# A token embedding and its normalizations as one pipelined block, and two normalizations in a row as one pass

## What was changed

The embedding and the first two normalizations become one block. The ids come in four transfers of 1024 tokens to all 128 partitions, and each of four groups of eight tiles goes through one-hot, product, copy, centring, square, root and scaling on its own. Row 0 of the token table is unused by the reference's embedding (token 0 counts as zero); it now holds the position rows, and row 0 of the one-hot matrix holds the flags, so one product a tile does both. Two normalizations in a row become one: the second mean is zero, and the second variance follows from the first, so one root of the first variance with a changed scale and epsilon gives the product of both factors. Where the result of the first normalization alone is also needed (after the first attention), a second root gives it. Removed lines of the old embedding are left out here.

```diff
--- before.py
+++ after.py
-def embed(m, tokens, token_W, pe_rows, iota):
...
+def embed(m, a, X):
     nc, tag = m.nc, m.stage("embed")
+    GROUP_T, GROUPS = BANK // D, NT * D // BANK
+    WIDE = GROUP_T * P
     with ExitStack() as c:
+        ids = m.sbuf(tag + "_ids", [P, N], I32, c)
+        onehot = m.sbuf(tag + "_onehot", [P, N], F32, c)
+        table = m.sbuf(tag + "_table", [VOCAB, 2 * D], F32, c)
+        marks, raw = m.sbuf(tag + "_marks", [P, 2], F32, c), m.sbuf(tag + "_raw", [1, N], I32, c)
+        is_sep, is_pad = (m.sbuf(tag + n, [1, S], F32, c) for n in ("_is_sep", "_is_pad"))
+        square, affine = m.sbuf(tag + "_square", [P, NT * D], F32, c), m.sbuf(tag + "_affine", [P, 2 * D], F32, c)
+        stat, eps_col = m.sbuf(tag + "_stat", [P, 4 * NT], F32, c), m.sbuf(tag + "_eps", [P, 1], F32, c)
+        sums, means, var, root = (stat[:, k * NT:(k + 1) * NT] for k in range(4))
+        raw_in, col_in, ident_in, loaded, affine_in, marked, hot, summed, kept, centred, squared, spread, rooted, step = (
+            m.sem(tag + n) for n in ("_raw_in _col_in _ident_in _loaded _affine_in _marked _hot _summed _kept _centred _squared _spread _rooted "
+                                     "_step").split())
+        ids_in = [m.sem(f"{tag}_ids_in{k}") for k in range(GROUPS)]
         block = c.enter_context(nc.Block())
+        ids_dram = a["tokens"].rearrange("s b -> (s b)")
+        columns = lambda g: slice(g * WIDE, (g + 1) * WIDE)
+        of_group = lambda t, g: t[:, g * BANK:(g + 1) * BANK].rearrange("p (t c) -> p t c", c=D)
+        of_tiles = lambda t, g: t[:, g * GROUP_T:(g + 1) * GROUP_T]
+        shape = [P, GROUP_T, D]
         @block.sync
         def _(sp):
+            sp.dma_start(marks[:], a["marks"]).then_inc(col_in, 16)
+            sp.dma_start(ids[:, columns(0)], ids_dram[columns(0)].partition_broadcast(P)).then_inc(ids_in[0], 16)
+            sp.dma_start(table[:], a["table"]).then_inc(loaded, 16)
+            sp.dma_start(raw[:], ids_dram.rearrange("(o n) -> o n", o=1)).then_inc(raw_in, 16)
+            for g in range(1, GROUPS):
+                sp.dma_start(ids[:, columns(g)], ids_dram[columns(g)].partition_broadcast(P)).then_inc(ids_in[g], 16)
+            sp.dma_start(m.ident[:], a["ident"]).then_inc(ident_in, 16)
+            for k, name in enumerate(("ln_gamma", "ln_beta")):
+                sp.dma_start(affine[:, k * D:(k + 1) * D], a[name].partition_broadcast(P)).then_inc(affine_in, 16)
+        @block.tensor
+        def _(pe):
+            pe.wait_ge(loaded, 16)
+            for t in range(NT):
+                g, j = t // GROUP_T, t % GROUP_T
+                if j == 0:
+                    pe.wait_ge(hot, g + 1)
+                last = nc.tensor.matmul(m.bank(g)[:, j * D:(j + 1) * D], onehot[:, t * P:(t + 1) * P], table[:, t // TPB * D:(t // TPB + 1) * D], start=True,
+                                        stop=True)
+                if j == GROUP_T - 1:
+                    last.then_inc(summed, 1)
+        @block.scalar
+        def _(act):
+            for g in range(GROUPS + 1):
+                if g < GROUPS:
+                    act.wait_ge(summed, g + 1)
+                    nc.scalar.activation(m.H[:, g * BANK:(g + 1) * BANK], m.bank(g), ACT.Copy).then_inc(kept, 1)
+                    act.wait_ge(centred, g + 1)
+                    nc.scalar.activation(square[:, g * BANK:(g + 1) * BANK], X[:, g * BANK:(g + 1) * BANK], ACT.Square).then_inc(squared, 1)
+                    act.wait_ge(spread, g + 1)
+                    nc.scalar.activation(of_tiles(root, g), of_tiles(var, g), ACT.Sqrt, bias=eps_col[:, 0:1],
+                                         scale=(1 + LN_EPS) / D).then_inc(rooted, 1)
         @block.vector
         def _(dve):
+            n = 0
+            def done(instruction):
+                nonlocal n
+                n += 1
+                instruction.then_inc(step, 1)
+                dve.wait_ge(step, n)
+            def finish(g):
+                dve.wait_ge(rooted, g + 1)
+                done(nc.vector.reciprocal(of_tiles(root, g), of_tiles(root, g)))
+                done(nc.vector.tensor_tensor(of_group(X, g), of_group(X, g), bcast(of_tiles(root, g), shape, 2), ALU.mult))
+                dve.wait_ge(affine_in, 32)
+                done(nc.vector.tensor_tensor(of_group(X, g), of_group(X, g), bcast(affine[:, 0:D], shape, 1), ALU.mult))
+                done(nc.vector.tensor_tensor(of_group(X, g), of_group(X, g), bcast(affine[:, D:2 * D], shape, 1), ALU.add))
+            dve.wait_ge(col_in, 16)
+            for g in range(GROUPS):
+                dve.wait_ge(ids_in[g], 16)
+                if g == 2:
+                    dve.wait_ge(raw_in, 16)
+                    nc.vector.tensor_scalar(is_sep[:], raw[:, 0:S], float(SEP_ID), None, ALU.is_equal).then_inc(marked, 1)
+                    nc.vector.tensor_scalar(is_pad[:], raw[:, S:N], float(PAD_ID), None, ALU.is_equal).then_inc(marked, 1)
+                    dve.wait_ge(marked, 2)
+                    nc.vector.tensor_tensor(is_sep[:], is_sep[:], is_pad[:], ALU.mult).then_inc(marked, 1)
+                    dve.wait_ge(ids_in[3], 16)
+                    dve.wait_ge(marked, 3)
+                    nc.vector.tensor_scalar(ids[0:1, S:N], is_sep[:], 1.0, -1.0, ALU.mult, ALU.add).then_inc(marked, 1)
+                    dve.wait_ge(marked, 4)
+                if g < 2:
+                    nc.vector.tensor_scalar(onehot[:, columns(g)], ids[:, columns(g)], marks[:, 0:1], marks[:, 1:2], ALU.is_equal,
+                                            ALU.max).then_inc(hot, 1)
+                else:
+                    nc.vector.tensor_scalar(onehot[:, columns(g)], ids[:, columns(g)], marks[:, 0:1], None, ALU.is_equal).then_inc(hot, 1)
+            done(nc.vector.memset(eps_col[:], LN_EPS * LN_EPS))
+            dve.wait_ge(ident_in, 16)
+            nc.vector.tensor_copy(m.ident_r[:], m.ident[:])
+            for g in range(GROUPS):
+                dve.wait_ge(kept, g + 1)
+                done(nc.vector.tensor_reduce(of_tiles(sums, g), of_group(m.H, g), axis=AX.X, op=ALU.add))
+                done(nc.vector.tensor_scalar(of_tiles(means, g), of_tiles(sums, g), 1.0 / D, None, ALU.mult))
+                nc.vector.tensor_tensor(of_group(X, g), of_group(m.H, g), bcast(of_tiles(means, g), shape, 2), ALU.subtract).then_inc(centred, 1)
+                if g:
+                    finish(g - 1)
+                dve.wait_ge(squared, g + 1)
+                nc.vector.tensor_reduce(of_tiles(var, g), of_group(square, g), axis=AX.X, op=ALU.add).then_inc(spread, 1)
+            finish(GROUPS - 1)
+def normalize_twice(m, src, dst, eps, eps_again, gamma=None, beta=None, once=None):
+    nc, tag = m.nc, m.stage("norm")
+    with ExitStack() as c:
+        square = m.sbuf(tag + "_square", [P, NT * D], F32, c)
+        stat = m.sbuf(tag + "_stat", [P, 5 * NT], F32, c)
+        affine = m.sbuf(tag + "_affine", [P, 2 * D], F32, c)
+        eps_col = m.sbuf(tag + "_eps", [P, 2], F32, c)
+        sums, means, var, root, root_once = (stat[:, k * NT:(k + 1) * NT] for k in range(5))
+        step, loaded = m.sem(tag + "_step"), m.sem(tag + "_loaded")
+        centred, squared, rooted = (m.sem(tag + n) for n in ("_centred", "_squared", "_rooted"))
+        block = c.enter_context(nc.Block())
+        shape = [P, NT, D]
+        loads = [(k, v) for k, v in enumerate((gamma, beta)) if v is not None]
+        halves = [slice(k * NT * D // 2, (k + 1) * NT * D // 2) for k in range(2)]
+        in_half = lambda t, k: t[:, halves[k]].rearrange("p (t c) -> p t c", c=D)
+        of_half = lambda t, k: bcast(t[:, k * NT // 2:(k + 1) * NT // 2], [P, NT // 2, D], 2)
+        @block.sync
+        def _(sp):
+            for k, v in loads:
+                sp.dma_start(affine[:, k * D:(k + 1) * D], v.partition_broadcast(P)).then_inc(loaded, 16)
+        @block.scalar
+        def _(act):
+            for k in range(2):
+                act.wait_ge(centred, k + 1)
+                nc.scalar.activation(square[:, halves[k]], dst[:, halves[k]], ACT.Square).then_inc(squared, 1)
+            act.wait_ge(step, 5)
+            nc.scalar.activation(root, var, ACT.Sqrt, bias=eps_col[:, 0:1], scale=(1 + eps_again) / D).then_inc(rooted, 1)
+            if once is not None:
+                nc.scalar.activation(root_once, var, ACT.Sqrt, bias=eps_col[:, 1:2], scale=1.0 / D).then_inc(rooted, 1)
+        @block.vector
+        def _(dve):
+            n = 0
+            def done(instruction):
+                nonlocal n
+                n += 1
+                instruction.then_inc(step, 1)
+                dve.wait_ge(step, n)
+            done(nc.vector.tensor_reduce(sums, tiles(src), axis=AX.X, op=ALU.add))
+            done(nc.vector.tensor_scalar(means, sums, 1.0 / D, None, ALU.mult))
+            for k in range(2):
+                nc.vector.tensor_tensor(in_half(dst, k), in_half(src, k), of_half(means, k), ALU.subtract).then_inc(centred, 1)
```

(54 more changed lines are left out.)

## The program it belongs to

```python
def embed(sequence, token_W, pe):            # sequence (2, 2048), 0 <= token < 128
    tok = token_W[sequence] * (sequence != 0)[..., None]
    # walking along the first axis (2 steps): a PAD that follows a SEP is skipped and
    # gets no position row; any other token gets row pe[0] or pe[1]
    return tok + where(skip, 0, pe[step - pads])

def layernorm(x, eps):  return (x - mean(x)) / sqrt(var(x) + eps)
def rmsnorm(x, w):      return x * rsqrt(mean(x * x) + 1e-6) * w

h  = embed(...)
x  = layernorm(layernorm(h, 1e-5), 1e-5) * ln_gamma + ln_beta   # into attention 1 (relative)
h  = h + attention1(x)
n  = layernorm(h, 1e-5)
n  = n + attention2(rmsnorm(n, ln1_w))                          # causal
h  = n + experts(rmsnorm(n', ln2_w))
h  = layernorm(h) ; h = h + attention3(...)                     # wide
x  = layernorm(layernorm(h, 1e-5), 1e-5) * gamma + beta         # into the last experts
```

## Where the time went without the edit

| | before |
|---|---|
| median of 3 runs | 2987.33 us (2986.82 to 2992.53) |
| profiled execution | 2985.76 us, span 2984.0 us |
| granted TensorE clock, mean | 0.946 |
| TensorE (PE) busy | 2553.8 us (86% of the span) |
| VectorE (DVE) busy | 1854.2 us (62%) |
| ScalarE (ACT) busy | 1308.9 us (44%) |
| GpSimd (POOL) busy | 448.2 us (15%) |

### Its profile

How to read it: one execution, slowest core, us unless ns; L and a number is a source line. 1 busy time by engine, 2 the same in 40 slices (tenths; PEclk the granted TensorE clock), 3 DMA queues, 4 the chain that set the end, 5 groups by cost and what they waited for, 6 DMA issues and landing times. The chain is left out here.

```text
span 2984.0 us, 44686 instructions
## 1 busy us (share of the span) xinstructions
PE 2553.8 (86%) x16776; PEld 1466.0 (49%) x16776; DVE 1854.2 (62%) x3645; ACT 1308.9 (44%) x2520; POOL 448.2 (15%) x1172
## 2 busy tenths in 40 slices
PE   5678898898988578875876999999999999999567
PEld 4345566666665334434444555555555555555343
DVE  3645555555553578865775666666666666666444
ACT  0213444444444146662332555555555555555434
POOL 0233333333333212221000000000000000000000
PEclk9999999999999579996995999999999999999779
DMA  0370331132300232200000000000000000000000
GB/s 30 124 155 6 51 51 24 28 51 51 51 1 1 47 45 33 33 1 26 1 1 9 1 1 1 1 1 1 1 1 1 1 1 1 1 1 1 1 18 13
DMA packets 25405, 64.64 MB, mean 22 GB/s; under 512 B 12905, under 2 KB 13868, under 8 KB 20044
## 3 DMA queue, kind: packets, MB, share of 16 engines
q1 hardware_dynamic: 25196, 61.79, 10.6%
HBM read 30.13 MB, written 9.44 MB: 13 GB/s over the span
## 5 line engine op out<-in xcount | busy, mean ns | idle before, releaser
L1132 DVE TENSOR_REDUCE wide_part<-psum 128x1 f32<-128x512 f32 x1024 | 656.9, 683 | 104.6 <-PE psum L1115 99.0
L432 ACT ACTIVATE wide_probs<-psum 128x512 f32<-128x512 f32 x1024 | 528.6, 604 | 399.1 <-PE psum L1127 373.5
L399 PE MATMUL psum<-wide_probs,X 128*64 128x512 f32 x2048 | 495.7, 605 | 0.0
L959 DVE TENSOR_REDUCE relative_part<-psum 128x1 f32<-128x512 f32 x360 | 233.0, 686 | 119.0 <-PE psum L931 61.0
L1115 PE MATMUL psum<-XH,wide_QH 64*128 64x512 f32 x1024 | 240.8, 463 | 28.8 <-DVE wide_part L1132 28.1
L399 PEld LDWEIGHTS psum<-wide_probs,X 128*64 128x64 f32 x2048 | 124.2, 136 | 230.0 <-issue 148.8
L530 POOL TENSOR_TENSOR H<-H,wide_scaled 128x256 f32<-128x256 f32 x64 | 47.0, 734 | 1181.5 <-DVE wide_scaled L471 1181.5
L1123 PE MATMUL psum<-wide_QH,XH 64*128 64x512 f32 x512 | 201.4, 393 | 0.0
L1122 PE MATMUL psum<-wide_QH,XH 64*128 64x512 f32 x512 | 201.4, 393 | 0.0
L1126 PE MATMUL psum<-wide_QH,XL 64*128 64x512 f32 x512 | 200.7, 392 | 0.0
L1127 PE MATMUL psum<-wide_QH,XL 64*128 64x512 f32 x512 | 200.5, 392 | 0.0
(11 more groups left out here) (308 smaller groups left out, 5157.3 us busy)
## 6 DMA issues: line engine op xcount, KB each, us to landing
rel_L<-turned SPq DMA_DIRECT2D x32, 512.0 KB, 12.1
turned<-rconst_staged SPq DMA_DIRECT2D x32, 256.0 KB, 2.4
rel_Q<-rel_R SPq DMA_DIRECT2D x48, 128.0 KB, 5.5
rel_K<-rel_R SPq DMA_DIRECT2D x48, 128.0 KB, 6.3
causal_Q<-turned SPq DMA_DIRECT2D x42, 128.0 KB, 5.3
causal_K<-turned SPq DMA_DIRECT2D x18, 128.0 KB, 6.3
ids<-tokens_dram SPq DMA_DIRECT2D x1, 2048.0 KB
rconst_turn<-rel_turn_dram SPq DMA_DIRECT2D x1, 2048.0 KB, 10.5
```

The costliest lines, as they stand in the source:

```text
L399: last = nc.tensor.matmul(m.bank(O_BANK)[g * W:(g + 1) * W, seen:], ops.values_of(i.g, i.y * GROUP + r), probs[(i.cycle * GROUP + r) % AHE ...
L432: nc.scalar.activation(probs[n % AHEAD][:, seen:], m.bank(S0 + n % SBANKS)[:, seen:], ACT.Exp).then_inc(exp_done, 1)
L959: return nc.vector.tensor_reduce(out, bank, axis=AX.X, op=ALU.max)
L1132: ops.maximum = lambda i, r, bank, out: nc.vector.tensor_reduce(out, bank, axis=AX.X, op=ALU.max)
```

## Timing with the edit

New time over old: 0.9783, so faster.

The kernel takes 2924.54 us (median of 4 runs, 2922.9 to 2925.69) against 2987.65 us before, measured beside it: a ratio of 0.9783, 95% interval 0.9772 to 0.9795, or 63 us less. The forecast of 2922 us, with a range of 2909 to 2934, holds it.

The account below looks back on a forecast made before the run. The prediction took the front and two later pairs of normalizations as stretches everything else waits for; 50 + 4.4 + 10.9 = 65 us saved, so 2987.3 - 65 = 2922 us, range 2909 to 2934.

Parts of the forecast that it names:

- the front: Embedding and its two normalizations: VectorE ends near 39 us instead of 88.5, 50 us saved.
- later pairs: Two later pairs of normalizations: the first saves 4.4 us, the last 10.9 us as its second pass goes whole.
- The normalizing chain: In the front, expected last: VectorE free near 17, four groups of about 5.2 us, a last finish of 2, end near 39.
- 0.62 us a product: TensorE in the front: the 32 products left take about 20 us from near 6 us and end near 26.
- one way to a slower kernel: After the front, granted clock 0.5 instead of 1.00: up to 140 us added, about 3060 us; chance of slower 0.03.

## Afterwards

### Why the prediction was right

The main cause of the measured 63 us is the front (embedding and first two normalizations), which ends 48.7 us earlier: the first transfer of the next stage goes out at 40.29 us instead of 88.97. The forecast had 50. With the new front alone, and both later pairs of normalizations as before, the kernel took 2939.04 us, a ratio of 0.9827 (0.9813 to 0.9842) to the kernel before measured beside it; the whole change has 0.9783. Its span was 15.1 us longer than that of the whole change, and the two later pairs account for 14.9 of it.

**Where the front's 48.7 us come from.** The products end 38.1 us earlier (23.3 instead of 61.4). Of that, 16.1 are the earlier start (5.8 instead of 21.9, since the first products no longer wait for every transfer and for the flags). Another 25.4 are the products themselves (39.5 to 14.1), and 3.4 go back to a wait between the two halves, for the one-hot matrix that holds the flags. From the last product to VectorE's end it is 39.8 - 23.3 = 16.5 us instead of 88.5 - 61.4 = 27.1, which gives the other 10.6. That is the second pass, though in the new front it can't be told apart from the grouping. With one unsplit joint pass behind the products it can: 16.2 us from the last product to VectorE's end, 10.9 less than before, and the second pass of before took 10.5 us (73.41 to the final scaling at 83.88), after a block change of 0.5. No run tried the earlier start alone, or the joint pass alone; their shares are read from the rows.

**The normalizing chain is last, not the products.** Forecast, and right: products end at 23.3 and VectorE at 39.8. The forecast had VectorE free near 17 (measured 17.04), 5.2 us a group (5.48, the first 4.41), a last finish of 2 (2.4) and the end near 39 (39.8). The 17 was partly luck. It let the ids come 3 us earlier, but the flags began 2.1 us earlier than the old one-hot matrix (9.40 instead of 11.48); that only the last half of the one-hot matrix stands in this chain (1.42 us instead of 2.35) made up for it.

**Not forecast: normalizing in groups is worth nothing here.** With one unsplit joint pass behind the products the kernel took 2925.24 us, and the next stage's first transfer went out at 40.42. VectorE can't start on the groups before its own flags and one-hot matrices are done, at about 17 us. From then the groups, each a row of handovers with ScalarE, take it 22.8 us to 39.8; the unsplit pass starts at 24.6 and takes 15.3. The two end together.

**Mis-sized: 0.62 us a product, so products "near 26".** They ended at 23.3: at 0.44 us each they took 14.1 us instead of 20, and the wait of 3.4 us in the middle was not in the forecast. The 0.62 went with the alternation of products of 128 rows and of one row, which is gone. With the one-row product put back into the new front the pace was 0.62 us again, the kernel took 2939.16 us, and TensorE became the last chain. With a 128-row product in its place it was 0.43 us and 2927.27 us. The Trainium skill, "TensorEngine Tiling (Array Packing)", Key Properties, says that a change of tiling mode, not just of tile, drains TensorE. The trace agrees with such a cost, about 0.19 us a product (0.62 - 0.43), but does not show which modes the two products ran in. The slip cost the forecast nothing, as products were not the last chain.

**The pairs.** The later pairs saved 4.2 us against 4.4 forecast, and 10.7 against 10.9. The first ran 16.2 us to the next stage's first transfer instead of 20.4, the last 15.8 to the next stage's first work instead of 26.6.

**The clock.** The forecast named one way to a slower kernel: the granted clock after the front, read as 1.00, falls to 0.50 because the front keeps TensorE busy for less. It did not come: the attention after the front, from its first product to the first sum of the first later pair, took 869.3 us before and 870.2 after. But there was no 1.00 to lose right after the front. The traces have no clock entry before 238.4 us (before) and 187.4 us (after), and a stretch without entries is printed as 1.00; products of one line of that attention took 789 and 790 ns up to these times, and 495 and 496 ns from then on. From the first transfer after the front, TensorE was slow for 149 us before the change and for 147 us after it.

The clock after the last pair is no loss of the change either. In the ten microseconds after it the granted clock was 0.50, where the same stretch before had 0.77, and of 63.0 us gained up to there, 60.8 are left at the end of the traced span. But the runs with one unsplit pass, with the one-row product and with the 128-row product have the same last pair, and there the clock was 0.73, 0.72 and 0.75. From that point to the end of the span took 155.7 us before and 157.9 after, and between 153.9 and 156.9 in the four other runs. So the 2.2 us lie within what one execution differs from the next.

### What to carry to other kernels

When a stage is a chain of blocks, add up when its last input is ready and how long the work behind it takes; splitting that work into groups pays only if the engine that does it is free early. Here it was busy with making the inputs until 17 us, and merging two passes into one gave all that the part of the front behind the products gained. Keep the shapes of successive small products alike: folding a one-row product into an unused row of a 128-row product saved the new front 14.0 us, and 12.0 of these come with the single row, not with the number of products. Before a clock column is read as full speed, compare the durations of one line early and late.

### What was not expected of the hardware

- Products of the same operand types and outputs, accumulated in pairs, take 0.43 us each when all have 128 rows and 0.62 when every second one has a single row. Next to 128-row products a one-row product is not a cheap one. All these paces were taken while TensorE was slow (next point).
- The granted clock is printed as 1.00 in the front, but the trace has no clock entry there, and the durations are those of the lower level. In the kernel after, an instruction of 64 columns took 421 ns (median) in the front. In the stage after the last pair, instructions of 128 columns took 421 ns where the recorded clock was 0.50 (2765 to 2775 us); in the kernel before, the same ones took 273 ns where it was 1.00 (2833 to 2838 us). In that order, with minimum, median and maximum in ns, then first and last start in us:

```profile
L107 PE MATMUL psum<-embed_table,embed_onehot x64: 421/421/477, 5.8 to 22.9; 128*128 128x64 f32 x64
...
L1280 PE MATMUL psum<-ident_sb,split_twice x32: 421/421/477, 2766.0 to 2774.5; 128*128 128x128 f32 x32
...
L1177 PE MATMUL psum<-ident_sb,split_twice x16: 272/273/327, 2832.8 to 2836.4; 128*128 128x128 f32 x16
```

- From 40 to 187 us, after the front, TensorE was busy for 117.7 of 147 us in the kernel after, and still at the slow durations. No run here shows what let the clock rise then.
